# Seven jobs with s summed in column groups, scaled as 128x288 and spread by DMA

**Trace summary.** The page is one execution under the profiler, slowest core; times in us unless marked ns, Lnnn a source line. Parts: engine busy times, 40 slices in busy tenths (PEclk is TensorE's granted clock), DMA queues, the critical chain, the costliest instruction groups (busy, mean ns, idle before and its releaser), DMA issues.

```text
span 128.0 us, 2213 instructions; the slowest of 8 cores (124.7 to 128.0 us)
## 1 busy us (share of the span) xinstructions
PE 114.3 (89%) x676; PEld 102.1 (80%) x676; DVE 108.1 (84%) x267; ACT 102.1 (80%) x171; POOL 98.5 (77%) x58
## 2 busy tenths in 40 slices
PE   4997998997899899989999999999998999998930
PEld 4775674786899799879898989998997979997720
DVE  1225965999969999999999999999999988889990
ACT  4219879999859999999999989999899999644400
POOL 5000079999749999999999998999999899996000
PEclk9999999999679999999999999999999999999995
DMA  3989999999810946991085564388919409599996
GB/s 89 232 261 308 337 326 341 301 364 332 313 46 0 183 186 119 207 343 73 0 161 205 109 147 189 122 161 167 344 73 177 192 0 187 113 284 251 354 409 254
DMA packets 6699, 26.42 MB, mean 206 GB/s; under 512 B 800, under 2 KB 800, under 8 KB 6688
## 3 DMA queue, kind: packets, MB, share of 16 engines
q1 hardware_dynamic: 5040, 19.79, 43.6%
q0 software_dynamic: 1648, 6.50, 26.6%
HBM read 10.36 MB, written 9.44 MB: 155 GB/s over the span
## 4 chain that ended last, share of the span: by engine, by line
DVE 43%; PE 21%; issue 12%; DMA 10%; ACT 8%; SPq 2%; DVEq 0%; ACTq 0%
DVE z_ps L717 16%; DVE x_sb L725 11%; PE z_ps L588 10%; DMA x_sb<-x 10%; PE s_ps L567 9%; DVE s_sb L647 6%; DVE y_sb L717 4%; ACT act_junk L405 3%; ACT x_hi L389 3%; ACT s_sb L427 2%; PE s_ps L558 2%; SPq L349 1%; DVE beta L697 1%; DVE mean_w L679 1%; DVE stat_ps L689 1%
## 5 line engine op out<-in xcount | busy, mean ns | idle before, releaser
L468 POOL TENSOR_TENSOR x_lo<-x_sb,x_hi 128x1152 fp32r<-128x1152 f32 x29 | 79.8, 2833 | 3.0 <-PE z_ps L588 2.5
L427 ACT ACTIVATE s_sb<-s_ps,s_bias,inv_var 128x1152 f32<-128x1152 f32 x26 | 34.1, 1310 | 8.2 <-PE s_ps L567 3.4
L717 DVE SCALAR_TENSOR_TENSOR z_ps<-z_ps,beta,s_sb 128x576 f32<-128x576 f32 x42 | 34.4, 819 | 2.1 <-PE z_ps L588 1.0
L405 ACT ACTIVATE act_junk<-x_sb 128x1152 bf16<-128x1152 f32 x30 | 34.6, 1155 | 0.7 <-DMA x_sb<-x 0.7
L725 DVE TENSOR_TENSOR x_sb<-z_ps,x_sb 128x576 f32<-128x576 f32 x42 | 31.8, 756 | 0.8
L588 PE MATMUL z_ps<-x_hi,wt_hi 128*128 128x288 f32 x116 | 27.6, 320 | 3.9 <-DVE x_sb L725 3.0
L588 PEld LDWEIGHTS z_ps<-x_hi,wt_hi 128*128 128x128 f32 x116 | 19.2, 190 | 8.0 <-DVE x_sb L725 6.6
L588 PE MATMUL z_ps<-x_lo,wt_hi 128*128 128x288 f32 x116 | 25.1, 298 | 0.0
L588 PE MATMUL z_ps<-x_hi,wt_lo 128*128 128x288 f32 x116 | 25.0, 297 | 0.0
L567 PE MATMUL s_ps<-x_hi,ones 128*128 128x384 f32 x87 | 22.0, 362 | 1.4 <-DVE s_sb L647 0.9
L567 PE MATMUL s_ps<-x_lo,ones 128*128 128x384 f32 x87 | 20.2, 340 | 0.0
(11 more groups left out here) (61 smaller groups left out, 111.5 us busy)
## 6 DMA issues: line engine op xcount, KB each, us to landing
x_sb<-x SPq DMA_DIRECT2D x16, 576.0 KB, 17.0
out<-x_sb SPq DMA_DIRECT2D x15, 576.0 KB, 3.2
x_sb<-y_sb POOLq DMA_DIRECT2D x11, 576.0 KB, 5.2
w_in<-w SPq DMA_DIRECT2D x2, 448.0 KB, 9.1
out<-x_sb SPq DMA_DIRECT2D x2, 288.0 KB, 3.0
b_in<-b POOLq DMA_DIRECT2D x2, 3.5 KB, 8.0
```

What stands on the lines that cost most here:

```text
L405: nc.scalar.activation(act_junk[:, n % 2], x_sb[:, g], ACT.Square, accum_out=to).then_inc(squared, 1)
L427: nc.scalar.activation(thirds(s_sb[:, p % S_RING]), s_ps[:, :, 0:S_COLS], ACT.Identity, scale=inv_var[:, column:column + 1], bias=s_bias[: ...
L468: nc.gpsimd.tensor_tensor(lo_of(p), x_sb[:, g], hi_of(layer, g).bitcast(F32), ALU.subtract).then_inc(lo_ready, 1)
L717: nc.vector.scalar_tensor_tensor(out=to, in0=z, scalar=beta[:, column:column + 1], in1=unit_of(s_sb[:, p % S_RING], a), op0=ALU.add, op1=A ...
```

**Old kernel.**

- time, median of 3 runs: 130.16 us (129.91 to 131.04)
- the profiled execution: its own time: 129.75 us
- its span on the slowest core (core 6): 128.0 us
- spans of the 8 cores: 124.7 to 128.0 us
- PE, DVE, ACT, POOL busy: 114.3, 108.1, 102.1, 98.5 us
- moved by DMA: 26.42 MB, mean 206 GB/s

**Task.**

```python
def _gn(v, G=32, eps=1e-5):                 # group norm, no affine
    g = v.reshape(B_, H_, W_, G, C_ // G)
    m = jnp.mean(g, axis=(1, 2, 4), keepdims=True)
    s = jnp.var(g, axis=(1, 2, 4), keepdims=True)
    return ((g - m) / jnp.sqrt(s + eps)).reshape(v.shape)

def conv(x, kernel_w, kernel_b):            # x is (4, 128, 192, 192), K = 7
    kern = jnp.einsum('bchw,fc->bfhw', x, kernel_w) + kernel_b[None, :, None, None]
    kern = kern.reshape(B, O, K, H, W)
    return jnp.einsum('bchw,bokhw->bohw', x, kern)

x = x + conv(_gn(x), L0_conv_kernel_w, L0_conv_kernel_b)
x = x + conv(_gn(x), L1_conv_kernel_w, L1_conv_kernel_b)
```

**Patch.** The sums of seven jobs (SPREAD_BY_DMA: 13, 16, 18, 21, 24, 26, 28) are made by four matmuls instead of six: each takes a quarter of the pixels of x itself in fp32 (288 of 1152) against 32 columns of ones, and puts them on another 32 partitions of one PSUM bank. ACT scales the 128x288 result into s_row. Four DMAs write one partition of each quadrant to memory, and one DMA reads the 1152 numbers back to all 128 partitions of s_wide, which DVE multiplies with. Three of the seven jobs (16, 13 and 18, the pairs (0, 10), (1, 4), (1, 7)) also join NATIVE: their z is made from x in fp32, and they have no x_lo, and no x_hi in layer 1. The other four still make z of high and low parts. The other lists are placed anew. DVE scales s for seven jobs instead of six, POOL makes 5 x_hi of layer 1 instead of 8 and ACT 9 instead of 8, group 6 takes the place of group 10 among the DMA adds, and two jobs in ORDER change places.

```diff
-ORDER = "00001011000101011010010010111111"
-CHAIN_SIZES = (1, 2, 3, 3, 2, 4, 5, 1, 2, 3, 2, 4)
-NATIVE = ((0, 0), (0, 1), (0, 2))
-ADD_BY_DMA = (0, 1, 2, 3, 4, 5, 7, 8, 9, 10, 11)
-HI1_ON_ACT = (5, 7, 8, 9, 10, 11, 12, 13)
-SUM1_FROM_HI = (8, 9, 10, 11)
-S_ON_DVE = (2, 3, 6, 8, 12, 13)
+ORDER = "00001011000011010110010010111111"
+CHAIN_SIZES = (1, 2, 3, 3, 2, 4, 4, 2, 3, 3, 2, 3)
+NATIVE = ((0, 0), (0, 1), (0, 2), (0, 10), (1, 4), (1, 7))
+ADD_BY_DMA = (0, 1, 2, 3, 4, 5, 6, 7, 8, 9, 11)
+HI1_ON_ACT = (3, 5, 6, 8, 9, 10, 11, 12, 14)
+SUM1_FROM_HI = (8, 9, 10, 11, 12)
+S_ON_DVE = (2, 3, 5, 10, 12, 14, 23)
+SPREAD_BY_DMA = (13, 16, 18, 21, 24, 26, 28)
...
+S_PLACES = (-0.9, 1.15, 3.05, 5.05, 7.05, 8.05, 10.05, 12.05, 14.05, 16.05, 18.1, 20.05, 21.05, 23.05, 23.15,
+    25.05, 27.05, 29.05, 32.05, 33.05, 35.05, 37.05, 40.05, 42.05, 44.05, 45.05, 47.05, 49.05, 51.05, 56.05, 58.05,
+    60.05)
...
+SP_ORDER = (("store", 0), ("store", 1), ("store", 2), ("rows", 13), ("spread", 13), ("rows", 16), ("spread", 16),
+    ("store", 3), ("store", 4), ("rows", 18), ("spread", 18), ("rows", 21), ("store", 5), ("spread", 21), ("store",
+    6), ("store", 7), ("rows", 24), ("spread", 24), ("rows", 26), ("spread", 26), ("store", 8), ("rows", 28),
+    ("spread", 28), ("store", 9), ("store", 10), ("store", 12), ("store", 11), ("store", 13), ("store", 14))
...
+            def write_rows(p):
+                i = SPREAD_BY_DMA.index(p)
+                wait_s(sp, p)
+                for j in range(ROWS):
+                    sp.dma_start(s_rows[i, j:j + 1], s_row[QUADRANT * j:QUADRANT * j + 1, i % ROW_RING]).then_inc(s_written[p], 16)
+
+            def spread(p):
+                i = SPREAD_BY_DMA.index(p)
+                sp.wait_ge(s_written[p], 16 * ROWS)
+                if i >= SPREAD_RING:
+                    sp.wait_ge(y_ready, UNITS * (SPREAD_BY_DMA[i - SPREAD_RING] + 1))
+                sp.dma_start(s_of(p), s_rows[i].rearrange("j n -> (j n)").partition_broadcast(C)).then_inc(s_spread[p], 16)
...
+                if p in SPREAD_BY_DMA:
+                    i = SPREAD_BY_DMA.index(p)
+                    if i >= ROW_RING:
+                        act.wait_ge(s_written[SPREAD_BY_DMA[i - ROW_RING]], 16 * ROWS)
+                    nc.scalar.activation(s_row[:, i % ROW_RING], s_ps[:, 0, 0:ROW], ACT.Identity,
+                                         scale=inv_var[:, column:column + 1],
+                                         bias=s_bias[:, column:column + 1]).then_inc(s_ready, 1)
+                    return
...
+                if p in SPREAD_BY_DMA:
+                    for j in range(ROWS):
+                        at = slice(QUADRANT * j, QUADRANT * (j + 1))
+                        mm = nc.tensor.matmul(s_ps[at, 0, 0:ROW], ones[:, 0:QUADRANT].bitcast(F32),
+                                              x_sb[:, g, ROW * j:ROW * (j + 1)], start=True, stop=True)
+                    mm.then_inc(sums_ready, 1)
+                    return
...
                 if a == 0:
                     wait_step(dve, plan.chain_of[layer, g], "beta")
-                    wait_s(dve, p)
+                    if p in SPREAD_BY_DMA:
+                        dve.wait_ge(s_spread[p], 16)
+                    else:
+                        wait_s(dve, p)
```

More of the change, by code:

```diff
@@ L43 @@
+HI1_ON_ACT = (3, 5, 6, 8, 9, 10, 11, 12, 14)
+SUM1_FROM_HI = (8, 9, 10, 11, 12)
+S_ON_DVE = (2, 3, 5, 10, 12, 14, 23)
+SPREAD_BY_DMA = (13, 16, 18, 21, 24, 26, 28)
 LO_ON_DVE = ()
 SQUARE0_ON_DVE = (0, 1)
-HI0_PLACES = (-0.95, 0.1, 0.2, 0.3, 1.05, 1.4, 1.6, 5.05, 7.25, 7.2, 10.1, 11.05, 11.4, 11.3, 16.1, 18.1)
-SQUARE0_PLACES = (None, None, 0.15, 1.15, 1.1, 1.2, 4.1, 1.25, 5.25, 5.1, 9.05, 7.15, 15.1, 11.25, 20.05, 19.1)
-HI1_PLACES = (-0.9, 5.05, 6.05, 7.05, 9.05, 10.05, 15.1, 11.15, 14.05, 17.1, 20.1, 21.1, 23.1, 25.05, 29.05, 30.1)
@@ L49 @@
[L49 to L56, removed]
@@ L57 @@
-STAT_PLACES = (-0.85, 1.1, 4.05, 7.1, 12.05, 17.05, 25.05, 31.05, 35.05, 41.05, 46.1, 54.05)
+HI0_PLACES = (-0.95, 0.1, 0.15, 0.3, 1.2, 1.25, 4.1, 4.3, 4.15, 6.1, 9.05, 13.2, 15.05, 16.15, 17.1, 21.05)
+SQUARE0_PLACES = (None, None, 0.25, 1.15, 1.05, 1.4, 1.5, 1.6, 4.25, 7.1, 9.25, 13.05, 13.15, 18.1, 16.1, 19.1)
+HI1_PLACES = (3.05, 5.05, 6.05, 6.05, None, 9.3, 11.1, 11.2, 13.3, 18.05, 21.1, 21.2, 22.25, 28.1, 28.1, 30.05)
+SQUARE1_PLACES = (0.4, 1.3, 1.55, 8.1, 8.05, 9.15, 11.05, 11.15, 16.05, 21.15, 20.05, 22.1, 22.2, 25.05, 26.1,
+    28.05)
@@ new lines @@
+MEAN_SQUARE_PLACES = (-0.9, 0.35, 1.35, 4.05, 7.05, 9.1, 13.1, 17.05, 19.05, 22.05, 26.05, 28.15)
+ROOT_PLACES = (-0.85, 0.45, 1.45, 4.2, 7.15, 9.2, 13.25, 17.15, 19.15, 22.15, 26.15, 28.2)
+W_ACT_PLACES = {("weights", 0): 0.05, ("weights hi", 0): 0.2, ("weights", 1): 0.5, ("weights hi", 1): 1.1}
+S_PLACES = (-0.9, 1.15, 3.05, 5.05, 7.05, 8.05, 10.05, 12.05, 14.05, 16.05, 18.1, 20.05, 21.05, 23.05, 23.15,
+    25.05, 27.05, 29.05, 32.05, 33.05, 35.05, 37.05, 40.05, 42.05, 44.05, 45.05, 47.05, 49.05, 51.05, 56.05, 58.05,
+    60.05)
@@ L58 @@
+STAT_PLACES = (-0.85, 1.1, 4.05, 7.1, 12.1, 18.05, 23.1, 30.05, 34.05, 41.05, 47.1, 54.05)
 W_PE_PLACES = {("warm up", 0): -0.95, ("turn", 0): -0.8, ("rows", 0): -0.75, ("turn", 1): 1.05}
@@ L61 @@
                (3.05, 3.1, 3.15, 3.2, 3.25, 3.3, 3.35, 3.4, 3.45),
[10 rows of a table removed]
-OTHER_DVE_PLACES = {("square", 0): -0.95, ("biases", 0): -0.8, ("square", 1): -0.65, ("biases", 1): -0.6, ("rows",
[L73 to L80, removed]
[10 rows of a table added]
+OTHER_DVE_PLACES = {("square", 0): -0.95, ("biases", 0): -0.8, ("square", 1): -0.65, ("biases", 1): -0.6, ("rows",
+    0): -0.55, ("scale sums", 2): 6.05, ("scale sums", 3): 11.1, ("scale sums", 5): 16.1, ("scale sums",
+    10): 37.15, ("scale sums", 12): 43.1, ("scale sums", 14): 47.1, ("scale sums", 23): 84.1}
+ADD_PLACES = {0: 8.05, 1: 10.05, 2: 10.1, 3: 17.05, 4: 17.1, 5: 20.05, 6: 21.05, 7: 22.05, 8: 26.05, 9: 28.05,
+    11: 30.1}
+W_LO_PLACES = {0: -0.95, 1: 4.05}
+SP_ORDER = (("store", 0), ("store", 1), ("store", 2), ("rows", 13), ("spread", 13), ("rows", 16), ("spread", 16),
+    ("store", 3), ("store", 4), ("rows", 18), ("spread", 18), ("rows", 21), ("store", 5), ("spread", 21), ("store",
+    6), ("store", 7), ("rows", 24), ("spread", 24), ("rows", 26), ("spread", 26), ("store", 8), ("rows", 28),
+    ("spread", 28), ("store", 9), ("store", 10), ("store", 12), ("store", 11), ("store", 13), ("store", 14))
 WARM_UP = (14,)
@@ L87 @@
 S_RING = 2
+SPREAD_RING = 3
+ROW_RING = 2
+ROWS = 4
 Y_RING = 3
@@ L122, in __init__ @@
         self.split = [[g for g in range(groups) if (l, g) not in NATIVE] for l in range(LAYERS)]
+        self.scaled = [p for p in range(len(self.jobs)) if p not in SPREAD_BY_DMA]
         self.split_jobs = [p for p, job in enumerate(self.jobs) if job not in NATIVE]
@@ L177, in build @@
     UNIT = N // UNITS
+    ROW = N // ROWS
+    QUADRANT = C // ROWS
     Z_COLS = UNIT // Z_BANKS
@@ L194, in build @@
         s_sb = sb("s_sb", [C, S_RING, N])
+        s_row = sb("s_row", [C, ROW_RING, ROW])
+        s_wide = sb("s_wide", [C, SPREAD_RING, N])
         y_sb = sb("y_sb", [C, Y_RING, N]) if ADD_BY_DMA else None
         act_junk = sb("act_junk", [C, 2, N], BF16)
-        sum_junk = sb("sum_junk", [C, max(1, len(NATIVE)), N], BF16)
+        sum_junk = sb("sum_junk", [C, max(1, sum(l == 0 for l, g in NATIVE)), N], BF16)
         dve_junk = sb("dve_junk", [C, max(1, len(SQUARE0_ON_DVE)), N], BF16)
@@ L221, in build @@
         ident = sb("ident", [C, C])
+        s_rows = nc.dram_tensor("s_rows", [max(1, len(SPREAD_BY_DMA)), ROWS, ROW], F32, kind="Internal").ap()
         s_ps = ctx.enter_context(nc.psum_tensor("s_ps", [C, S_BANKS, 512], F32))
@@ L236, in build @@
         y_added = {g: sem(f"y_added{g}") for g in ADD_BY_DMA}
+        s_written = {p: sem(f"s_written{p}") for p in SPREAD_BY_DMA}
+        s_spread = {p: sem(f"s_spread{p}") for p in SPREAD_BY_DMA}
         stored = sem("stored")
@@ L321, in wait_s, with s_of, wait_s_free @@
                 e.wait_ge(s_ready, sum(q not in S_ON_DVE for q in range(p + 1)))
+        def s_of(p):
+            if p in SPREAD_BY_DMA:
+                return s_wide[:, SPREAD_BY_DMA.index(p) % SPREAD_RING]
+            return s_sb[:, plan.scaled.index(p) % S_RING]
+        def wait_s_free(e, p):
+            i = plan.scaled.index(p) - S_RING
+            if i >= 0:
+                e.wait_ge(y_ready, UNITS * (plan.scaled[i] + 1))
         def by_dma(p):
@@ L351, in _, with store @@
                     sp.dma_start(w_in[:, 1], w1.rearrange("(o k) c -> o (k c)", k=TAPS)).then_inc(w_loaded[1], 16)
-            last = GROUPS - 1
-            for g in STORE_ORDER:
+            def write_rows(p):
[9 more added lines that the diff above has]
+                sp.dma_start(s_of(p), s_rows[i].rearrange("j n -> (j n)").partition_broadcast(C)).then_inc(s_spread[p], 16)
+            def store(g):
                 if g in ADD_BY_DMA:
@@ L359, in _ @@
```

(30 more changed lines are left out.)

**Estimate beforehand.** Four engines were taken as nearly full from 30 to 110 us, with DVE setting the end after the change: 4.2 us of its idle time recovered less 1.5 us added gives 2.7 us, so 127.4 us, between 124.4 and 131.2.

**Outcome.** The kernel now needs 15.5% more time.

The kernel after takes 150.47 us (median of 4 runs, 150.06 to 152.21) where the kernel before takes 130.03 us: the ratio is 1.155, with a 95% interval of 1.143 to 1.168. It is 20.4 us slower. The profiled execution spans 148.0 us on its slowest core (core 7), and 140.6 us on its fastest. A median here is over all executions of a kernel, and those among them in a slower state, with a lower clock on the cores of one die, lift it by at most 1.0 us, while each ratio is of the others alone.

The account below looks back on a forecast made before the run.

Parts of the forecast that it names:

- POOL, ACT and PE get slack: From 30 to 110 us: POOL loses 8.5 us of x_lo plus three x_hi, ACT 6 us, PE 5.3 us; DVE sets the end.
- traffic in the sum: On DMA, busy 0.58 of the stretch from 30 to 110 us: seven spreads of 0.6 MB are added.
- the strongest way to the other side: At seven spread jobs: scaling, writes and read back outlast the sums' lead, DVE stands 0.7 us each, 4.9 us, time 132.3 us.
- The column groups run side by side, at 0.7 us: Narrow sums on PE: four column groups run together, 0.7 us with some loss, against 2.17 us one after another.
- 5.3 us less on PE: Sums of seven jobs on PE: 7 x 0.75 us saved, from 1.46 us per split sum to 0.7 us.
- 4.2 us of DVE's idle time recovered, 1.5 us added: DVE: 4.2 us of idle time recovered in all, less 1.5 us for scaling one s more, leaving 2.7 us gained.
- not one more: ACT's work: one x_hi more was set against 6 us less for seven scalings.
- the column groups one after another: Weaker rival, chance 0.1: on PE column groups run serially, 5.0 us more with 3.9 us to spare, about 131.5 us.

**Why the prediction was wrong.**

The main cause: for seven jobs s now reaches DVE by a trip through memory, and the trip is longer than the lead, the time until DVE wants the numbers. From the end of the narrow scaling to the landing of the spread it took 10.9 to 13.2 us for four of the seven jobs, and the order of the work leaves 6.1 to 7.4 us. With all transfers kept, but DVE multiplying with a tile already there, the kernel took 137.2 us instead of 150.5 us, and DVE ended at 127.2 instead of 145.1 us.

- "POOL, ACT and PE get slack": right. From 30 to 110 us POOL is busy 53.5 us instead of 76.2, ACT 63.7 instead of 75.0. It was of no use, since DVE stood idle 16.4 us of these 80 instead of 4.5.
- The spread was treated as traffic in the sum, and its latency only as the strongest way to the other side, at 0.7 us for each of seven jobs: 4.9 us, 132.3 us in all. This is the step that failed. The term is 12.1 us of idle time in front of four jobs (4.5, 1.7, 4.2 and 1.8 us), and more behind it. The trip has four stages in a row (the issue of four writes, their landing, the issue of the read, its landing), and the page of the kernel before has rows to price them by (the last number is the median us from issue to landing):

```profile
out<-x_sb SPq DMA_DIRECT2D x15, 576.0 KB, 3.2
x_sb<-y_sb POOLq DMA_DIRECT2D x11, 576.0 KB, 5.2
```

By an estimate from these, if the small ones land no sooner, two dependent transfers take 6.4 us or more, and with five issues they could hardly come back in the 6 to 7 us that three to five halves give.
- What the wait sets off was left out. Once DVE stands, PE stands too, and it comes back slower. From 70 to 130 us the mean granted clock is 0.87 of 2.4 GHz in the kernel after, and 0.99 in the kernel with transfers and no wait. The lines are the granted clock in tenths over 40 equal slices of the span, of the kernel after and then of the other:

```profile
PEclk9999999999999999999999879999559998579996
```

```profile
PEclk9999999999599999999999999999999999999965
```

In the kernel after the clock is at 1.2 GHz from 83.8 to 87.2, from 104.2 to 111.1 and from 124.7 to 131.6 us, where PE had just been idle for 4.0, 3.9 and 1.7 us; in the other it is at 1.2 GHz from 33.5 to 37.0 us, and then at 2.4 GHz until 129 us. Six matmuls of a half take 1.81 us right after the second of these gaps, at 1.2 GHz, and 0.79 us at 2.4 GHz in the other kernel. DVE's waits for products grow from 3.3 to 8.1 us. 12.1 and 4.8 us are 16.9 of the 17.9 us by which DVE ends later. The clock is the one part of this that was not isolated. The Trainium skill ("TensorE: Matmul & The Clock Gate", HAM oscillation) says that idle gaps between bursts of matmuls lower the clock. The trace agrees: the clock fell at 104.2 us, in a gap of 3.9 us.
- "The column groups run side by side, at 0.7 us": right. They take 0.62 us on the chain at full clock, where native full-width sums take 2.14 us for the same 1152 columns. The Trainium skill ("TensorE: Matmul & The Clock Gate", packing small matmuls) has such tiles run concurrently. The trace agrees, with a factor of about 3.5 for four tiles.
- "5.3 us less on PE" was mis-sized. The split sums were priced at 1.46 us from the busy time of two groups, but records of neighbouring matmuls overlap: on the chain, with transfers and no wait, they take 1.05 to 1.32 us. And a native half of z takes about 1 us where a split one takes 0.8, so three more native jobs give some back. With neither wait nor transfers PE was busy 113.9 us, against 114.3 us before.
- "4.2 us of DVE's idle time recovered, 1.5 us added" fails even without the spread's cost: with neither wait nor transfers the kernel took 131.6 us, 1.1% above before (0.6 to 1.6%), and DVE was idle 6.5 us from 30 to 110 us, more than the 4.5 us of before. PE was no shorter (113.9 us), and for a long stretch the chain ran through it.
- Two slips changed little. ACT makes 21 x_hi before and after, not one more. And with the column groups one after another, 5.0 us more of PE less the 3.9 us to spare give 131.3 us, not 131.5. The strongest way to the other side, 132.3 us, was the right mechanism, but lay outside the stated range.

A part of that stretch, in the kernel with transfers and no wait, where PE is busy 9.9 of the 10 us from 76 us on, from its chain of waits (start us, duration, what):

```profile
76.39 0.62 PE s_ps L617 x8
77.01 1.17 PE z_ps L656 x4
78.18 1.05 PE s_ps L632 x6
79.23 0.79 PE z_ps L656 x6
...
80.69 0.91 PE z_ps L656 x6
81.60 1.05 PE s_ps L632 x6
82.65 1.94 PE z_ps L656 x8
84.59 0.62 PE s_ps L617 x8
```

Here x8 on s_ps is one set of column groups, x6 on s_ps a split set, x6 on z_ps a split half, x4 a native half and x8 two native halves. One native job costs 1.94 us for its products, a split one some 1.6 to 1.7 us: what the narrow sums save, 0.4 to 0.7 us, the native products take back in part.

That the traffic itself was cheap for the engines was assumed rightly: with transfers and no wait DVE ended at 127.2 us, without them at 127.4 us. It cost 4.5 us at the end, where the last stores took 7.0 to 9.2 us to land instead of 2.5 to 5.7; in the kernel after DVE ends so late that 2.9 us remain behind it, as without the transfers. Undoing the spread alone is no repair: with every s at full width in the new order, the kernel took 141.7 us. Shortening the trip does not save it either: 143.2 us with nine neighbouring stores left out, 144.3 us without the wait for the writes, 138.7 us with both. The last two read other numbers from memory, so their output is not the reference's.

**What to carry to other kernels.**

Before work is moved from an engine to a detour through memory, write down two numbers: the lead, from the moment the value is made to the moment its reader wants it, and the trip, as the sum of issues and of each dependent transfer at its loaded landing time. If the trip is longer, the difference is paid by the reader for each such job, and on a chain of engines that hand buffers to each other it is paid by all of them. Free time on other engines is worth nothing until the engine or the hand-over that carries the chain gets shorter; price its work by the chain, not by group sums of overlapping records.

**What the runs showed that was not expected.**

- Without the nine stores, four writes of 1.1 KB took 2.0 us from the first issue to the last landing for one job, and 4.7 us for the next. The last of the four had landed 1.1 us after its issue began in the first case, and 3.4 us in the second. The Trainium skill ("DMA: Bandwidth & Descriptors", latency and other measured facts) puts the fixed cost of a DMA at about 2 us. The trace lies on both sides of that, 1.1 and 3.4 us.
- A read of 4.6 KB to 128 partitions landed in 4.1 us (median) without nine stores around it, in 5.3 us with them (once in 9.9 us), and in 6.9 us when the writes ran beside it as well.
- Starting the read earlier made it land slower (6.9 instead of 5.3 us, and without the nine stores 5.0 instead of 4.1 us), so the time gained was less than the write leg that was taken out.
- With the transfers but without the wait, DVE was no slower, and the kernel still ended 4.5 us later: the last eight stores took 7.0 to 9.2 us to land instead of 2.5 to 5.7. Two of them had been held 4.5 and 5.2 us in the in-order queue of SyncE, behind its waits for small writes that have nothing to do with them. How this and the added traffic share the 4.5 us stays open.
